# Single PSUM banks, a due time per step, and reciprocals spread by a copy and two transposes

**Profile.** How to read it: one execution, slowest core, us unless ns; L and a number is a source line. 1 busy time by engine, 2 the same in 40 slices (tenths; PEclk the granted TensorE clock), 3 DMA queues, 4 the chain that set the end, 5 groups by cost and what they waited for, 6 DMA issues and landing times.

```text
span 1891.6 us, 32242 instructions
## 1 busy us (share of the span) xinstructions
PE 1703.6 (90%) x9844; PEld 1273.3 (67%) x9844; DVE 1317.5 (70%) x3794; ACT 854.2 (45%) x2168; POOL 251.0 (13%) x181
## 2 busy tenths in 40 slices
PE   2487999989999999989999999989999999998875
PEld 2365777767776777767776777767776777766653
DVE  3684677767776767767767867767776877766663
ACT  1113545454445445554455445453445445465530
POOL 1101111121102011121002011020012111031000
PEclk9698999999999999999999999999999999999987
DMA  6590000000000000000000000000000000000000
GB/s 184 77 158 1 12 4 4 4 13 4 4 4 16 1 7 4 1 16 4 4 4 16 2 4 4 4 17 4 4 4 16 1 4 4 4 4 4 4 4 6
DMA packets 24437, 29.99 MB, mean 16 GB/s; under 512 B 2806, under 2 KB 19222, under 8 KB 24246
## 3 DMA queue, kind: packets, MB, share of 16 engines
q1 hardware_dynamic: 21616, 23.86, 5.8%
q10 hardware_dynamic: 2054, 2.11, 0.4%
q0 software_dynamic: 576, 1.71, 0.3%
HBM read 18.23 MB, written 9.44 MB: 15 GB/s over the span
## 4 chain that ended last, share of the span: by engine, by line
PE 75%; DVE 9%; issue 7%; ACT 2%; POOL 0%; DVEq 0%; POOLq 0%; ACTq 0%
PE ring L1205 10%; PE ring L1359 8%; PE probs_t L1308 7%; PE attn_out L1320 7%; PE ring L1216 7%; PE ring L1273 6%; PE ring L1342 6%; PE ring L1376 5%; PE scores L1300 3%; PE scores L1299 3%; PE scores L1297 3%; PE ring L1281 3%; PE attn_out L1328 3%; DVE sb_late L1586 1%; PE ring L1368 1%
## 5 line engine op out<-in xcount | busy, mean ns | idle before, releaser
L1107 ACT ACTIVATE sb_late<-sb_late,sb_minus_max 128x512 f32<-128x512 f32 (+3 forms) x512 | 285.5, 558 | 213.4 <-DVE sb_minus_max L1586 211.5
L1586 DVE CUSTOM_DVE_ANT_0 sb_late<-scores,sb_toeplitz,sb_null_s 128x512 f32<-128x512 f32 (+3 forms) x512 | 273.6, 546 | 82.9 <-PE scores L1300 65.3
L1111 ACT ACTIVATE sb_late<-probs_t 128x256 f32<-128x256 f32 (+3 forms) x354 | 158.8, 449 | 264.7 <-PE probs_t L1308 242.0
L1308 PE MATMUL probs_t<-sb_ident,sb_late 128*128 128x128 f32 x1280 | 234.9, 282 | 34.5 <-DVE sb_late L1591 12.0
L1299 PE MATMUL scores<-sb_k_high,sb_qT 128*128 128x512 f32 (+3 forms) x512 | 220.3, 431 | 0.0
L1308 PEld LDWEIGHTS probs_t<-sb_ident,sb_late 128*128 128x128 f32 x1280 | 152.8, 141 | 99.2 <-issue 63.1
L1297 PE MATMUL scores<-sb_mask_row,sb_mask_one 128*128 128x512 bf16 (+3 forms) x512 | 155.4, 304 | 18.4 <-DVE sb_minus_max L1586 17.4
L1320 PE MATMUL attn_out<-sb_late,sb_values 128*64 128x256 f32 x1280 | 166.4, 389 | 3.9 <-DVE sb_late L1620 2.8
L1300 PE MATMUL scores<-sb_k_low,sb_qT 128*128 128x512 f32 (+3 forms) x512 | 164.3, 321 | 0.0
L1216 PE MATMUL ring<-sb_down_w,sb_hidT 128*128 128x256 f32 x640 | 152.5, 381 | 6.2 <-DVE sb_hidT L1483 5.8
L1216 PEld LDWEIGHTS ring<-sb_down_w,sb_hidT 128*128 128x128 f32 x640 | 117.9, 189 | 27.1 <-DVE sb_hidT L1483 12.6
(11 more groups left out here) (239 smaller groups left out, 3238.1 us busy)
## 6 DMA issues: line engine op xcount, KB each, us to landing
bias_rows<-sb_xnT SPq DMA_DIRECT2D x1, 5120.0 KB, 53.9
sb_x_tok<-in_x_dram SPq DMA_DIRECT2D x8, 512.0 KB, 4.2
sb_toeplitz<-bias_rows SPq DMA_DIRECT2D x16, 256.0 KB, 5.0
out_dram<-sb_late SPq DMA_DIRECT2D x32, 128.0 KB, 1.7
sb_down_w<-in_L_cond_w_down_dram POOLq DMA_DIRECT2D x1, 1024.0 KB, 8.1
sb_wq_w<-in_L_cond_Wq_dram ACTq DMA_DIRECT2D x1, 1024.0 KB
sb_wout_w<-in_L_cond_Wout_dram ACTq DMA_DIRECT2D x8, 128.0 KB
sb_stage<-in_L_cond_w_gate_dram SPq DMA_DIRECT2D x2, 512.0 KB, 11.4
```

Of the source, the lines that this page charges most:

```text
L1107: act.activation(prob[:, n % 3, 0:width], prob[:, n % 3, 0:width], ACT.Exp, scale=-1.0, bias=minus_max[:, n:n + 1], accum_out=row_sum[:, n ...
L1308: mm = pe.transpose(probs_t[:, j * P:(j + 1) * P], prob[:, n % 3, j * P:(j + 1) * P], ident[:, :])
L1586: dve.tensor_tensor_reduce(prob[:, n % 3, 0:width], scores[n % 2][:, 0:width], toeplitz[:, h, SEQ - width:SEQ], -1.0, null_s[:, t % 2, 1, ...
```

**Timings so far.**

| what | value |
|---|---|
| median of three runs | 1897.35 us (1896.89 to 1898.61) |
| the profiled execution | 1893.47 us, span 1891.6 us |
| TensorE busy (matmul rows) | 1703.6 us, 90% of the span |
| VectorE, ScalarE, GpSimd busy | 1317.5, 854.2, 251.0 us |
| mean granted TensorE clock | 0.97 |

**Task.**

```python
# layer 0: mixture of experts, 8 routed (top 2) and 2 shared, then a linear map W0 folded into the down weights
y  = sum_e w[t, e] * (leaky(x @ Wg[e]) * (x @ Wu[e])) @ Wd[e]  +  shared experts
x1 = x + y @ W0 + b0
# layer 1: attention, 16 heads of 64, keys and values shared by the heads, one null key, relative bias, causal
q, k = l2norm(ln(x1) @ Wq), l2norm(ln(x1) @ Wk);  s = 8 * q @ k.T + bias
p  = softmax([null, s]);  a = ln((p @ v) @ Wout) * g
# layer 1: feed-forward on inputs quantised to 4 bits in blocks of 16
out = x1 + fp4(silu(fp4(a) @ Fg) * (fp4(a) @ Fu)) @ Fd        # 704 hidden
```

**Modification.**

- **Banks.** The ring is counted as four banks. WO, XQ, DN, RT, KT and WN take one bank, the others an aligned pair (`banks_of`); a unit waits for the last users of its own banks, with one semaphore per bank.
- **Order.** `wanted`, `PACES` and `LEADS` go. `WANTED` holds a number for every single step in each of the five sections; steps of a kind stay in order (`ahead`). Costs of changed steps are new in `parts`.
- **Reciprocals.** ScalarE copies the four reciprocal columns, each spread over 64 columns, into `rden` [128, 2, 128], a single buffer, which waits for the PV of the group before. TensorE then makes two 128x128 transposes into `attn_out`.
- **HT and DN.** The hidden buffer is padded with zeros to 768 columns and the last weight rows with zeros: six full transposes, one copy on ScalarE, six full products. The null transposes are also made full (`null_n` has 128 columns).
- **Halves and release.** SI and SU are steps per half, and each half frees its own buffer. The query copy comes before the squares, which now read the copy. LNX waits for QT 6 in place of QT 5. `xqT` lies in the tail of the hidden buffer, `diffs` in `pick`.

```diff
-        "Q": "T3.43", "Qc": "A1.8", "Qs": "V1.34 G2.93", "Qr": "V1.45 A1.05 G2.4", "QT": "T.87", "QTr": "A.95",
+        "Q": "T3.43", "Qc": "A.95", "Qe": "A1.0", "Qs": "V1.34 G2.93", "Qr": "V1.45 A1.05 G2.4", "QT": "T.87", "QTr": "A.95",
...
-        "Tr": f"A{.05 + .107 * w}/V{.065 + .133 * w}", "PV": f"T{.55 + .43 * (i * PG // H + 1)}",
-
-        "NL": "V.08 A.1", "DE": "V.3", "RB": "A.3", "OE": "V.3",
+        "Tr": f"A{.05 + .107 * w}/V{.065 + .133 * w}", "PV": f"T{.36 + .43 * (i * PG // H + 1)}",
+
+        "NL": "V.08 A.1", "DE": "V.42 A.32", "RB": "A.3", "OE": "V.3",
...
-        "XF": f"V{F4X_TIMES[i % F4X]}", "XQ": "T.22", "XQr": "A.26", "GU": "T2.37", "SI": "A1.1 V.87", "SU": "V.87",
-        "HF": f"V{F4H_TIMES[i % F4H]}", "HT": "T.65", "HTr": "A.74", "KEEP": "G.97", "DN": "T2.88", "DNr": "V.34",
+        "XF": f"V{F4X_TIMES[i % F4X]}", "XQ": "T.22", "XQr": "A.26", "GU": "T2.37", "SI": "A.5 V.46", "SU": "V.46",
+        "HF": f"V{F4H_TIMES[i % F4H]}", "HT": "T.65", "HTr": "A.72", "KEEP": "G.97", "DN": "T2.6", "DNr": "V.34",
...
+ONE_BANK = {"WO", "XQ", "DN", "RT", "KT", "WN"}
+BANKS = 4
...
-        "LNX": [("LN", 0), ("QT", 5)], "NT": [("LNX", 0), ("Q", 3)], "NTr": [("NT", i)],
+        "LNX": [("LN", 0), ("QT", 6)], "NT": [("LNX", 0), ("Q", 3)], "NTr": [("NT", i)],
...
-        "DE": [("NL", i), ("X", i * PG + PG - 1)] + back("PV", i, 2, GROUPS),
+        "DE": [("NL", i), ("X", i * PG + PG - 1)] + back("PV", i, 1, GROUPS),
...
-        "SI": [("GU", 2 * i), ("GU", 2 * i + 1)], "SU": [("SI", i)], "HF": ([("HF", i - 1)] if i % F4H else []) + [("SU", i // F4H)],
+        "SI": [("GU", i)], "SU": [("SI", i)], "HF": ([("HF", i - 1)] if i % F4H else []) + [("SU", i // F4H * 2), ("SU", i // F4H * 2 + 1)],
...
-def wanted(kind, i, span, pace):
...
+def ahead(kind, i):
+
+
+    if kind in ("E", "Er", "D", "Dr"):
+        k = place(i)
+        return [(kind, EXPERTS[k - 1])] if k else []
+    length = counts().get(kind, 0)
+    if i:
+        return [(kind, i - 1)] if offset(kind, i - 1) <= offset(kind, i) else []
+    return [(kind, length - 1)] if length and offset(kind, length - 1) < offset(kind, 0) else []
...
+WANTED = (
+    {
+        "D": (202818, 35378, -84684, -21722, 115805, -34556, 92776, -94011, 187096, 257107,),
...
+def banks_of(kind, at):
+
+    if kind in ONE_BANK:
+        return (at,)
+    at = (at + 1) // 2 * 2 % BANKS
+    return at, at + 1
...
+    target = {(kind, i): wanted[kind][listed[kind].index(i)] for kind, i in steps}
...
-                if len(units) > 1:
-                    kind, i = units[-2]
-                    freer = (FREED_BY[kind], i // 2 if kind == "GU" else i)
-                    if freer not in done_at:
-                        continue
-                    waits = waits + [done_at[freer]]
-                if units and units[-1][0] == "GU" and units[-1][1] % 2 == 0 and s[0] != "GU":
+                held = [holder[k] for k in banks_of(s[0], at) if holder[k]]
+                if any(h not in done_at for h in held):
                     continue
+                waits = waits + [done_at[h] for h in held]
...
-            key = (round(start, 3), not urgent, target[s], s)
+            key = (start, not urgent, target[s], s)
...
+def tally(names):
+
+    return [sum(banks[0] == k for _, banks in names) for k in range(BANKS)]
...
+        hid_padded = of_late(HK * P)
+        hid = hid_padded[:, 0:HID]
...
-        xqT = sb("xqT", [P, DC, P])
+        xqT = hid[:, HID - DC * P:HID].rearrange("p (c t) -> p c t", c=DC)
...
+        def view(sec, *step):
+
+            banks, _ = sec.holds[step]
+            return ring[banks[0] // 2][:, banks[0] % 2 * 512:banks[0] % 2 * 512 + len(banks) * 512]
...
+            def queries_copied(sec, q, t):
+                w = filled(sec, "Q", t)
+                act.activation(qn[:, :, 0, :], w[:, :].rearrange("p (h d) -> p h d", h=H), ACT.Copy)\
+                   .then_inc(ring_freed[sec.bank("Q", t)], 1)
...
             def query_squares(sec, q, t):
-                w = filled(sec, "Q", t)
-                queries = w[:, :].rearrange("p (h d) -> p h d", h=H)
-                act.activation(qn[:, :, 1, :], queries, ACT.Square).then_inc(qsq_ready, 1)
-                act.activation(qn[:, :, 0, :], queries, ACT.Copy).then_inc(ring_freed[sec.pair("Q", t)], 1)
+                read(act, sec, "Q", t)
+                act.activation(qn[:, :, 1, :], qn[:, :, 0, :], ACT.Square).then_inc(qsq_ready, 1)
...
+            def reciprocals_spread(sec, q, g):
+                at = g % 2 * PG
+                act.wait_ge(den_ready, done(q * GROUPS, g))
+                act.wait_ge(pv_done, earlier1(q * GROUPS, g, 1))
+                act.activation(rden[:, :, :].rearrange("p c (r d) -> p c r d", r=2),
+                               den[:, 1, at:at + PG].rearrange("p (r c o) -> p c r o", c=2, o=1)
+                               .broadcast_to([P, 2, 2, DH]), ACT.Copy).then_inc(rden_ready, 1)
...
-            def gate_tanh(sec, q, t):
-                for i in range(2):
-                    w = filled(sec, "GU", 2 * t + i)
-                    a = act.activation(hid[:, i * HH:(i + 1) * HH], w[:, 0:HH], ACT.Tanh, scale=.5)
-                a.then_inc(gate_tanh_ready, 1)
+                act.activation(xqT[:, :, :], w[:, 0:DC * P], ACT.Copy).then_inc(ring_freed[sec.bank("XQ", t)], 1)
+
+            def gate_tanh(sec, q, i):
+                w = filled(sec, "GU", i)
+                half = i % 2 * HH
+                act.activation(hid[:, half:half + HH], w[:, 0:HH], ACT.Tanh, scale=.5).then_inc(gate_tanh_ready, 1)
 
             def hidden_transposed(sec, q, t):
                 w = filled(sec, "HT", t)
-                full = (HK - 1) * P
-                act.activation(hT[:, 0:HK - 1, :], w[:, 0:full], ACT.Copy)
-                act.activation(hT[0:HLAST, HK - 1, :], w[0:HLAST, full:full + P], ACT.Copy)\
-                   .then_inc(ring_freed[sec.pair("HT", t)], 1)
+                act.activation(hT, w[:, 0:HK * P], ACT.Copy).then_inc(ring_freed[sec.bank("HT", t)], 1)
...
-                pe.wait_ge(ring_freed[sec.pair(*step)], sec.free(*step))
-                return ring[sec.pair(*step)]
+                for bank, count in sorted(sec.frees_needed[step].items()):
+                    pe.wait_ge(ring_freed[bank], sec.frees(bank, count))
+                return view(sec, *step)
...
-                pe.wait_ge(den_ready, done(q * GROUPS, i))
-                at = i % 2 * PG
+                pe.wait_ge(rden_ready, done(q * GROUPS, i))
                 for c in range(2):
-                    for r in range(2):
-                        head = at + 2 * r + c
-                        mm = pe.matmul(attn_out[r * DH:(r + 1) * DH, (2 + c) * P:(3 + c) * P],
-                                       den[:, 1, head:head + 1].broadcast_to([P, DH]), ident[:, :], start=True, stop=True,
-                                       tile_position=(0, r * DH))
+                    mm = pe.transpose(attn_out[:, (2 + c) * P:(3 + c) * P], rden[:, c, :], ident[:, :])
...
+                pe.wait_ge(pad_set, 1)
                 pe.wait_ge(f4h_ready, done(q * TT, t))
                 for k in range(HK):
-                    cols = P if k < HK - 1 else HLAST
-                    mm = pe.transpose(w[0:cols, k * P:(k + 1) * P], hid[:, k * P:k * P + cols], ident[:, :])
+                    mm = pe.transpose(w[:, k * P:(k + 1) * P], hid_padded[:, k * P:(k + 1) * P], ident[:, :])
...
                 read(pe, sec, "HT", t)
                 for k in range(HK):
-                    r = P if k < HK - 1 else HLAST
-                    mm = pe.matmul(w[:, 0:D], hT[0:r, k, :], fd_w[0:r, k, :], start=(k == 0), stop=(k == HK - 1))
+                    mm = pe.matmul(w[:, 0:D], hT[:, k, :], fd_w[:, k, :], start=(k == 0), stop=(k == HK - 1))
...
-            def gate_silu(sec, q, t):
-
-                dve.wait_ge(gate_tanh_ready, done(q * TT, t))
-                for i in range(2):
-                    half = hid[:, i * HH:(i + 1) * HH]
-                    last = dve.scalar_tensor_tensor(out=half, in0=half, scalar=1.0,
-                                                    in1=ring[sec.pair("GU", 2 * t + i)][:, 0:HH], op0=ALU.add,
-                                                    op1=ALU.mult)
-                last.then_inc(silu_ready, 1)
-
-            def gated(sec, q, t):
-                dve.wait_ge(silu_ready, done(q * TT, t))
-                for i in range(2):
-                    half = hid[:, i * HH:(i + 1) * HH]
-                    dve.scalar_tensor_tensor(out=half, in0=half, scalar=.5,
-                                             in1=ring[sec.pair("GU", 2 * t + i)][:, 512:512 + HH], op0=ALU.mult,
-                                             op1=ALU.mult).then_inc(ring_freed[sec.pair("GU", 2 * t + i)], 1)
+            def gate_silu(sec, q, i):
+
+                dve.wait_ge(gate_tanh_ready, done(q * (2 * TT), i))
+                half = hid[:, i % 2 * HH:(i % 2 + 1) * HH]
```

(22 more changed lines are left out.)

333 lines of the change are left out of this document (241 added, 92 removed), and 180 rows, old and new, of tables (LEADS, WANTED).

**Estimate beforehand.** TensorE was taken as the bound, its matmul rows filling 90% of the span. 1893.5 - 28.2 (transposes) - 10.9 (padding) - 1.5 (end) - 45 (banks and order) = 1807.9, so 1812 us as median; range 1765 to 1875.

**After the run.** The kernel now needs 2.6% less time.

| | before | after |
|---|---|---|
| median, us | 1897.98 (1896.89 to 1902.37, 4 runs) | 1848.92 (1845.11 to 1855.33, 4 runs) |
| profiled execution, us | 1893.47, span 1891.6 | 1855.33, span 1853.3 |
| TensorE, VectorE, ScalarE busy, us | 1703.6, 1317.5, 854.2 | 1666.9, 1323.0, 908.6 |
| granted TensorE clock | 0.970 | 0.966 |

The changed kernel takes 0.9741 of the time before, with a 95% interval of 0.9709 to 0.9772: 49 us less. The forecast was 1812, so 37 us of the gain did not come. The page after, as in the earlier trace rows: busy time, the clock row, the chain's shares.

A forecast was written before the change was run, and what follows sets the result against it.

The forecast's parts named there:

- rival A: Order of steps: it brings nothing, waits stay 18.6 us per repetition; 1852.9 us, or 1857 as a median; chance 0.20.
- Part 5: Single banks and new order: TensorE waits less, 6.0 us per repetition, 45 us in all.
- part 4: Halves and earlier release: 1.5 us saved at the end of the span; the loop's share counted with banks and order.
- Part 1: Reciprocals on TensorE: two transposes for four products save 0.22 us in each of 128 groups, 28.2 us, all on its path.
- direct savings: The sum without any gain from the order, 40.6 us off 1893.5.
- Part 2: Spread on ScalarE: one activation of 0.375 us per group, 48 us on that engine, nothing on the path.
- Rival B: Spread on ScalarE becomes TensorE's wait: 0.7 us at all 128 groups, 90 us, so 1943 us; chance 0.09.
- Part 3: HT and DN: full rows remove 0.34 us for entering and leaving the 64-row form, 32 times, 10.9 us.
- Rival E: HT and DN: the padding does nothing, slow pieces have another cause; 10.9 us less gain, 1823 us; chance 0.02.
- Rival D: TensorE's clock: transposes for products make one more dip per repetition, 1.5 us each, 12 in all; 1824 us; chance 0.04.

The follow-up runs named there:

- e5 to e8: Loop written out in the kernel after (1829.48 us) and before (1874.89 us); short GpSimd bias addition in the kernel after (1832.83 us) and before (1883.77 us).
- e5: The kernel after with the loop over the six middle repetitions written out: 1829.48 us, ratio to before 0.9645.
- e4: The kernel before, its order kept, with the padding, the ScalarE spread into two buffers and the two transposes: 1889.64 us, ratio to before 0.9956.
- e1: The kernel after with the four products of before in place of spread and two transposes: 1865.94 us, ratio to before 0.9815.
- e3: The kernel before with only the padding of HT and DN, every engine's order kept: 1890.92 us, ratio to before 0.9951.
- e2: The kernel after without the padding (sixth transpose and down product at 64, two ScalarE copies): 1856.71 us, ratio to before 0.9778.
- e9: The kernel after with the four products of before and the short GpSimd bias addition: 1852.89 us, ratio to before 0.9767.

**Why the prediction was right, and where it was not.**

1849 us lies in the range (1765 to 1875), and faster was the forecast, but it is outside the forecast's own band (1785 to 1840), nearer to rival A (1857) than to the forecast. Nothing made up for the two terms that fell short: the padding came as priced, the transposes and the order did not, and the width of the range, drawn to reach rival A, is what holds the result.

- **Part 5, banks and order.** Priced at 45 us (46.5 with part 4), it brought 26 by the medians with the products in place and 41 with the transposes; the interval lengths give 3.9 us per repetition for 6.0. The step that failed is that the idle time of TensorE's rows would go from 8.9 to about 3 us. It stayed at 9.5 to 9.8: the stall at the turn is 2.8 us of it (2.1 before), and two waits of 1.5 and 1.1 us follow the collision. The order removed short waits on VectorE and put two longer ones in their place. It was made for costs in which a VectorE step doesn't depend on what GpSimd does. Of the 6.7 us between 203.6 and 210.3 the traces put at most 1.7 on the collision and 0.8 on the turn, and the medians of e5 to e8 don't confirm either as a difference between the kernels; the rest stays open.
- **Part 1, the transposes.** The price on the engine was right: 0.21 us against 0.22, with the slow piece moved as I said. The step that failed is "all on TensorE's path". Of 28 us about 14 reached the end in the new order, 21 where the bias addition was short, and nothing that can be told in the old order. Which of the two terms was off by more depends on the corner of the square from which one counts, since they help each other. This answers rival A as well: the direct savings that I held for sure (40.6 us) were not. With the old order kept, padding and transposes together brought 8.4 us (e4).
- **Part 2, the spread.** 52.5 us on ScalarE and no idle time of TensorE ahead of L1660. Rival B did not come about. A cost by what queues behind the spread isn't excluded: in e1, which has no spread, the transposes L1643 wait for ScalarE's copies 16.5 us in all and the PV products L1655 7.0; in the kernel after it is 17.2 and 10.2. No run separates this from TensorE simply arriving earlier.
- **Part 3, the padding.** 10.9 us priced, 9.3 measured alone, 7 with a wide interval undone in the new order. Rival E falls: short rows cost time in this kernel, 2.79 + 0.48 us before and 2.59 + 0.33 in e3. The sentence that I weighed from the Trainium skill (TensorE: Matmul & The Clock Gate, LDWEIGHTS), that a load follows columns and not rows, would have given nothing; e3 speaks against taking it for the cost of the whole unit.
- **Part 4, the end.** 1.5 us priced. The halves save 0.86 us (1.90 to 1.04). The down products are 1.17 shorter, but with short rows e2 has 4.47 there against 4.39, so their form gives about 0.1 and a higher granted clock the rest. The sum of 2.0 us comes near the price partly by luck.
- **Rival D, the clock.** The mean is 0.966 against 0.970. In the repetitions after it is 0.98 to 0.99, and there is one slow stretch in each, as rival D had it, but it stands behind the turn and doesn't go with the transposes: e1 with the products has it four times in five, e4 with the transposes once. Written out, with every transpose in place, there is none, and the five repetitions stand at 0.98 to 1.00, as before; one at 1.00 (busy time by stretch, e5):

```profile
807.50:1012.90 205.40, 197.30 (x1112) 149.93 (x1112) 156.81 (x457) 110.70 (x284) 30.13 (x20) 1.00 0.02 6
```

  This speaks against taking the rule of the Trainium skill (TensorE: Matmul & The Clock Gate, Part 4: PE-mode transpose), that transposes do not count as work for the clock, as a forecast for this kernel.
- The sections outside the five repetitions brought 13.7 us of the span's 38.3. The forecast had about a third of its sum there, so they came near their share.

**What to carry to other kernels.**

A TensorE row that covers 90% of the span doesn't put every saving on TensorE on the path. Before counting one, ask at each place whether another engine is ready a saving earlier; here between nothing (old order) and half (new order) of a saving of 28 us was cashed, and the open time of TensorE grew. An order that is worked out from fixed costs per step should know which steps share something: one GpSimd operation of 2.4 us lengthened the VectorE operation with two inputs in SBUF that it met. And a hardware loop has a price at each turn; writing six repetitions out was worth 18 and 22 us here, some two fifths of this whole change.

**What the runs showed of the hardware.**

- **A VectorE operation with two inputs in SBUF stands still beside a large GpSimd operation**, however small its own. 128x1024 elements took 3.42 us in place of 1.22 with a bias addition of 2.40 us that had begun 0.07 us earlier, and four columns took 1.79 us. All the operations lengthened here read two tensors in SBUF; a copy from PSUM beside the same addition (before, L1591 at 1039.15) kept its 0.29 us. The Trainium skill (SBUF — State Buffer, section SBUF: two separate sides) has this as a lock that whichever comes first holds for its whole instruction; the trace agrees, with 1024.45 + 2.40 + 1.22 = 1028.07 against 1024.52 + 3.42 = 1027.94. I had not weighed it in the prediction, where a new order decides what meets what.
- **The turn of the loop** stalls TensorE for 1.7 to 2.2 us before and 2.5 to 3.2 us after. In the kernel after most of the next products ran at the 1.2 GHz level (granted clock 0.60 in the mean of their last 3.7 us): weight loads took 0.34 us in place of 0.19, and eight records of L1608 5.39 us, where such a group elsewhere in that timeline takes 3.70. It doesn't follow at every turn: in e9 a stall of 2.78 us left the eight records at 3.69. Taking the turn away was worth 18 and 22 us for five of them, about 4 us each, more than the stall itself; for the kernel before, with one slow turn in five, what the rest is stays open. The Trainium skill (Runtime: NRT & Kernel Launch, Instruction fetch mechanics) says that a taken branch to a page that isn't at hand makes the engine wait for its instructions; it gives no price. That the wait is one for instructions is not shown here, only that it goes with the jump.
- **Behind products in the half-width column form** the next piece takes 0.14 to 0.15 us more, in both cases seen: 0.58 in place of 0.44 before (four transposes), 0.37 in place of 0.22 after (two). That the change of form is the cause is not shown apart from this.
- **Transposes among products did not bring the clock down.** A repetition of e5, without the stall, stood at 1.00 with all its float32 transposes.
